# A decoder block's attention: units in pairs, with one stretch of each array form per pair

### What is the reference?

```
xn  = layernorm(x) * ln_g + ln_b
q   = xn @ w_q.T        # 16 heads of 64
k,v = xn @ w_kv.T       # one head of keys and of values for all
sim = (q * scale**1.5) @ (k * scale**0.5).T
sim = where(j > i, -max, sim)          # causal
out = softmax(sim) @ v                 # 256 x 256 per head
y   = layernorm(out @ w_out.T) * lno_g + lno_b
x   = x + layernorm(y)
```

### What was edited?

The six units of a sequence become three pairs, and a window handles a pair: scores of both units of the next pair, turning of this pair's first unit, both masks, a piece of projection, turning of the second unit, another piece, then values of both units. The masks leave the function of the scores. There are two probability buffers instead of three; ScalarE copies the turned blocks of each pair's first unit, VectorE of the second. The outputs of a pair lie in ps_o, and where that is full, in ps_t, and each is read out in the next window. The output projection goes into the ring bank, and its buffer ob is doubled. All engines' orders follow. Lines taken out in longer runs are marked by "..." here; they stand in the kernel above.

```diff
-            T_DVE = (1, 3)
+            WINDOWS = 3
...
-            pb = [sb(f"pb{i}", 1024, F32, ph) for i in range(3)]
+            pb = [sb(f"pb{i}", 1024, F32, ph) for i in range(2)]
...
+            def bank_out(u):
+                if u in FIRST:
+                    return ps_o[:] if u == 2 else ps_t[:, 0:512]
+                return ps_t[:, 0:256] if u == 3 else ps_o[:, 256:512] if u == 1 else ps_o[:, 0:256]
+            def at_out(u):
+                return FIRST.index(u) * 512 if u in FIRST else 1024 + (0, 1, None, 2, 3)[u] * 256
+            def pair(b, w):
+                return [(b + w // WINDOWS, w % WINDOWS * 2 + i) for i in range(2)]
...
                     def attend(b, slot):
...
+                        for w in range(WINDOWS):
+                            if exists(b, w + 1):
+                                for nb, nu in pair(b, w + 1):
+                                    weigh(nb, nu)
+                            if w == 0 and within(b, 2):
+                                power(rs_y, ve_y, "var_y", b + 2, "pow_y")
+                            if w == 0 and within(b, 3):
+                                gather(b + 3, 1 - slot)
+                            if w == 1 and within(b, 2):
+                                power(rs_x[slot], ve_x, "var_x", b + 2, "pow_x")
+                            if w == 1 and later(b, 1):
+                                power(rs_o, ve_o, "var_o", b - 1, "pow_o")
+                            if w == 2 and later(b, 1):
+                                power(rs_o, ve_o, "var_p", b - 1, "pow_p")
...
                     def attend(b, slot):
...
+                        for w in range(WINDOWS):
+                            following = pair(b, w + 1) if exists(b, w + 1) else []
+                            for nb, nu in following:
+                                largest(nb, nu)
+                            copy_turned(b, 2 * w + 1)
+                            if w == 0 and within(b, 2):
                                 feed_first(b + 2, slot)
-                            if u == 3 and within(b, 2):
+                            if w == 1 and later(b, 1):
+                                tail_first(dve, b - 1, 1 - slot)
+                            for nb, nu in following[0:1]:
+                                invert(nb, nu)
+                            if w == 0 and later(b, 2):
+                                tail_third(dve, b - 2, slot)
+                            if w == 1 and within(b, 2):
                                 feed_second(b + 2, slot)
...
+                            if w == 2 and within(b, 2):
                                 normalise(b + 2, slot)
+                            if w == 2 and later(b, 1):
+                                tail_second(dve, b - 1, 1 - slot)
+                            for nb, nu in following[1:2]:
+                                invert(nb, nu)
...
+                    def take_z(n, slot):
                         act.wait_ge(q["ring_made"], copied(n, 1))
+                        if later(n, 2):
+                            take_projection(n - 2, slot, 1)
                         act.activation(xf[:], ring[:, 0:W], ACT.Identity, scale=lng[:, 0:1], bias=lnb[:, 0:1]).then_inc(q["ring_read"], 1)
...
                         act.wait_ge(q["max_ready"], b * UNITS + (u + 1))
-                        if later(b, 1) or u >= 3:
-                            act.wait_ge(q["t_made"], b * UNITS + (u - 2))
+                        if later(b, 1) or u >= 2:
+                            act.wait_ge(q["t_made"], b * UNITS + (u - 1))
                         s = banks_of(u)
                         for j in range(heads):
                             c = slice(j * size, (j + 1) * size)
-                            last = act.activation(pb[u % 3][:, c], s[:, c], ACT.Exp, bias=neg[u % 2][:, j:j + 1],
+                            last = act.activation(pb[u % 2][:, c], s[:, c], ACT.Exp, bias=neg[u % 2][:, j:j + 1],
                                                   accum_out=tot[u % 2][:, j:j + 1])
                         last.then_inc(q["exp_done"], 1)
                     def copy_turned(b, u):
                         act.wait_ge(q["t_made"], b * UNITS + (u + 1))
-                        if later(b, 1) or u >= 2:
-                            act.wait_ge(q["pv_made"], b * UNITS + (u - 1))
                         act.activation(pt[u % 2][:], ps_t[:], ACT.Copy).then_inc(q["t_act"], 1)
...
+                    def take_out(b, w):
+                        act.wait_ge(q["pv_made"], b * UNITS + (2 * w + 2))
+                        if w == 0:
+                            if later(b, 1):
+                                act.wait_ge(q["proj_made"], b * 2)
+                            act.activation(ot[:, 1024:1536], ps_o[:], ACT.Copy).then_inc(q["o_read"], 2)
                         else:
-                            c = 1024 + (0, 1, None, 2, 3)[u] * 256
-                            act.activation(ot[:, c:c + 256], ps_o[:, 0:256], ACT.Copy).then_inc(q["o_read"], 1)
-                    def take_projection(b, h):
+                            for u in (2 * w, 2 * w + 1):
+                                c = at_out(u)
+                                act.activation(ot[:, c:c + (512 if u in FIRST else 256)], bank_out(u), ACT.Copy).then_inc(q["o_read"], 1)
+                    def take_projection(b, slot, h):
                         act.wait_ge(q["proj_made"], b * 2 + (2 - h))
...
+                        if later(b, 2) and h == 1:
+                            act.wait_ge(q["tail_own"], b * TAIL - (TAIL + 4))
+                        c = W if h == 1 else D
+                        act.activation(ob[slot][:, h * D:(h + 1) * D], ring[:, c:c + D], ACT.Copy).then_inc(q["proj_read"], 1)
+                    def window(b, slot, w):
+                        other, prep = 1 - slot, within(b, 1)
+                        if w > 0:
+                            take_out(b, w - 1)
+                        elif later(b, 1):
+                            take_out(b - 1, 2)
+                        if w == 0 and later(b, 1):
+                            take_queries(b, slot, 3)
+                        if w == 1 and prep:
+                            take_keys(b + 1, other)
+                        elif w == 1:
+                            take_projection(b - 1, other, 0)
+                        if w == 2 and prep:
+                            take_queries(b + 1, other, 1)
+                        copy_turned(b, 2 * w)
+                        if prep:
+                            if w == 0:
+                                take_z(b + 1, other)
+                            elif w == 1:
+                                take_queries(b + 1, other, 0)
                             else:
...
+                                take_queries(b + 1, other, 2)
+                        elif w == 0:
+                            take_projection(b - 1, other, 1)
+                        if exists(b, w + 1):
+                            for nb, nu in pair(b, w + 1):
+                                exponent(nb, nu)
...
+                    def mask(u):
+                        s = banks_of(u)
                         for par in range(2):
                             half = s[:, par * 512:(par + 1) * 512]
                             if u in FIRST:
...
                     def turn(b, u):
                         pe.wait_ge(q["norm_ready"], b * UNITS + (u + 1))
...
+                        if u % 2 == 1:
+                            pe.wait_ge(q["t_act"], b * WINDOWS + (u + 1) // 2)
+                        elif later(b, 1) or u >= 2:
+                            pe.wait_ge(q["t_dve"], b * WINDOWS + u // 2)
+                            pe.wait_ge(q["o_read"], b * UNITS + u)
...
                     def values(b, slot, u):
-                        wait_copied(pe, b, u)
-                        if later(b, 1) or u >= 1:
+                        copied = b * WINDOWS + (u // 2 + 1)
+                        pe.wait_ge(q["t_dve" if u % 2 else "t_act"], copied)
+                        if u % 2 == 0 and (later(b, 1) or u >= 2):
                             pe.wait_ge(q["o_read"], b * UNITS + u)
-                        v = vv[slot]
+                        v, o = vv[slot], bank_out(u)
...
-                    def project(b, h, after):
-                        pe.wait_ge(q["o_read"], b * UNITS + (6 if h == 0 else 5))
-                        wait_copied(pe, *after)
+                    def project(b, h):
+                        pe.wait_ge(q["o_read"], b * UNITS + UNITS)
+                        o = ring[:, W:W + D] if h == 1 else ring[:, D:W]
                         for p in range(PAIRS):
                             c = p * P if h == 0 else 1024 + p * P
-                            last = pe.matmul(ps_t[:, 0:D], ot[:, c:c + P], wo[:, p * D:(p + 1) * D], start=(p == 0), stop=(p == PAIRS - 1),
```

(159 more changed lines are left out.)

1 line of the change is left out of this document (removed).

### What does the profiler show before the change?

The page is one execution under the profiler, slowest core; times in us unless marked ns, Lnnn a source line. Parts: engine busy times, 40 slices in busy tenths (PEclk is TensorE's granted clock), DMA queues, the critical chain, the costliest instruction groups (busy, mean ns, idle before and its releaser), DMA issues. The chain is left out here.

```text
span 1038.7 us, 19778 instructions
## 1 busy us (share of the span) xinstructions
PE 907.8 (87%) x5848; PEld 703.8 (68%) x5848; DVE 613.5 (59%) x1827; ACT 536.0 (52%) x1682; POOL 372.6 (36%) x710
## 2 busy tenths in 40 slices
PE   3683507989999999999999999999869999999996
PEld 1353407879767777667767766777647888888885
DVE  6797684335456556666655667664547646446543
ACT  2435103333587777777776778777642333332422
POOL 4105156021266656655665665654440000000000
PEclk9895557998999999999999999999979999999999
DMA  9100016565500000000000000000000000000000
GB/s 313 59 1 0 0 39 201 167 180 158 171 9 6 7 6 7 5 0 5 5 5 5 5 5 0 6 2 1 1 1 1 1 11 11 11 10 10 1 11 20
DMA packets 39713, 37.80 MB, mean 36 GB/s; under 512 B 4992, under 2 KB 31456, under 8 KB 39264
## 3 DMA queue, kind: packets, MB, share of 16 engines
q1 hardware_dynamic: 37600, 32.81, 10.5%
q0 software_dynamic: 2048, 4.20, 1.3%
HBM read 26.77 MB, written 10.22 MB: 36 GB/s over the span
## 5 line engine op out<-in xcount | busy, mean ns | idle before, releaser
L785 POOL TENSOR_SCALAR pb<-pb,rec 128x128 f32<-128x128 f32 (+1 forms) x512 | 212.8, 434 | 116.2 <-DVE rec L970 115.4
L1045 ACT ACTIVATE pb<-ps_s,neg 128x128 f32<-128x128 f32 (+1 forms) x512 | 207.8, 430 | 46.5 <-DVE neg L961 46.5
L961 DVE TENSOR_REDUCE neg<-ps_s 128x4 f32<-128x1024 f32 (+1 forms) x96 | 116.6, 1214 | 86.5 <-PE ps_s L1195 48.2
L1045 ACT ACTIVATION_READ_ACCUMULATOR pb<-ps_s,neg 128x1 f32 x512 | 110.6, 216 | 0.0
L1187 PE MATMUL ps_s<-kt,qt 64*128 64x128 f32 (+1 forms) x1024 | 109.8, 343 | 0.9 <-DVE res L934 0.8
L1212 PE MATMUL ps_t<-ident,pb 128*128 128x128 f32 x768 | 100.4, 274 | 2.3 <-POOL pb L785 1.6
L1187 PEld LDWEIGHTS ps_s<-kt,qt 64*128 64x128 f32 x1024 | 75.1, 186 | 34.2 <-issue 25.6
L1212 PEld LDWEIGHTS ps_t<-ident,pb 128*128 128x128 f32 x768 | 87.9, 141 | 8.8 <-POOL pb L785 3.1
L1377 POOL TENSOR_TENSOR rs_out<-ve_out,neg_half 128x4 f32<-128x4 f32 x8 | 8.1, 1007 | 224.9 <-DVE ve_out L1446 224.9
L1054 ACT ACTIVATE pt<-ps_t 128x1024 f32<-128x1024 f32 x64 | 65.6, 1026 | 43.0 <-PE ps_t L1212 42.9
L1169 PE MATMUL ring<-xf,wq 128*128 128x256 f32 x256 | 68.9, 392 | 8.6 <-ACT vv L1030 6.9
(11 more groups left out here) (266 smaller groups left out, 1934.4 us busy)
## 6 DMA issues: line engine op xcount, KB each, us to landing
w1b<-in SPq DMA_DIRECT2D x46, 256.0 KB, 3.0
sorted_x<-zero SPq DMA_DIRECT2D x1, 2944.0 KB, 12.6
xin<-sorted_x SPq DMA_DIRECT2D x46, 64.0 KB
sorted_y<-res SPq DMA_DIRECT2D x46, 64.0 KB, 2.9
xs<-in SPq DMA_DIRECT2D x4, 512.0 KB, 6.1
w<-in SPq DMA_DIRECT2D x1, 2048.0 KB, 18.2
w<-in SPq DMA_DIRECT2D x2, 1024.0 KB, 8.2
out<-xs SPq DMA_DIRECT2D x8, 256.0 KB, 2.3
```

The source lines that it names most:

```text
L785: last = pool.tensor_scalar(v, v, rec[u % 2][:, j:j + 1], 1.0, ALU.mult, ALU.mult)
L961: dve.reduce_max(neg[u % 2][:, 0:heads], banks_of(u).rearrange("p (e k) -> p e k", e=heads), AX.X, negate=True).then_inc(q["max_ready"], 1)
L1045: last = act.activation(pb[u % 3][:, c], s[:, c], ACT.Exp, bias=neg[u % 2][:, j:j + 1], accum_out=tot[u % 2][:, j:j + 1])
```

### What were the times without the change?

| what | before |
|---|---|
| time, median of 3 | 1040.65 us |
| profiled execution, span | 1040.5 us, 1038.7 us |
| busy over the span: TensorE, VectorE, ScalarE, GpSimd | 907.8, 613.5, 536.0, 372.6 us |
| busy from 500 to 550 us (attention): TensorE, VectorE, ScalarE, GpSimd | 49.34, 33.51, 37.09, 29.16 of 50.00 us |
| granted TensorE clock from 500 to 550 us | 1.00 |
| eight turnings, start to the next start (515.31 to 516.18 us) | 0.87 us |
| eight heads' exponentials (507.89 to 510.80 us) | 2.91 us |
| largest of a unit's rows, VectorE, mean | 1.21 us |
| copy of turned blocks: ScalarE (mean), VectorE | 1.03, 1.22 us |

### What happened to the run time?

Change in run time: -0.94%.

The kernel after takes 1032.07 us (median of 4 runs, 1031.06 to 1032.4) against 1041.38 us for the kernel before on the same chip: a ratio of 0.9906, 95% interval 0.989 to 0.9922. The gain is 9.3 us where 24 us were forecast. The profiled execution took 1031.83 us, its span is 1030.0 us.

What follows compares the result with a forecast made beforehand. TensorE (28.4 us per sequence) and the loop through the exponentials (about 28 us) were taken as nearly equal bounds; with hold-ups 29.0 us, 1.55 us saved sixteen times, about 24 us, giving 1017 us, between 996 and 1042.

Steps and rivals of the forecast that it cites:

- 24 us: Whole kernel: forecast saving, 1.55 us less in each of sixteen attention sequences (30.57 us before, 29.0 us forecast).
- the loop: Per attention sequence: last exponential, next pair's second scores, turning and masks, ring operation and ScalarE's reading, exponentials; about 28 us.
- 29.0 us per sequence: Attention: forecast time of one sequence after the change, against 30.57 us before, saving 1.55 us.
- late weighings and inversions: Attention pairs: GpSimd's weighing of an eight-head unit (3.12 us) and VectorE's late inversions hold up a turning here and there.
- 0.14 us per change of array form: TensorE in attention: estimated cost of each switch between 64-row scores, full-array work and 64-column values; 1.3 us saved per sequence.
- 9 changes fewer: TensorE per sequence: array form changes fall from 18 to 9, saving 1.3 us.
- 0.9 us of waits for the ring: TensorE per sequence: time waiting for ScalarE to empty the ring, some 0.9 us, should go.
- forecast 28.4 us: TensorE per sequence: what is left of 30.57 us after fewer form changes (1.3 us) and ring waits (0.9 us) go.
- forecast 1017 us: Whole kernel: predicted time after the change, between 996 and 1042 us; chance 0.72 for faster by over 0.2%.
- The strongest way to the other side: Attention pairs: inversions and weighings a further microsecond late per pair, 32 us per sequence, about 1063 us; slower had chance 0.20.

### Why the prediction had the direction right and the size wrong

**The main cause.** The regrouping shortened TensorE's work, as forecast, but one new wait took most of that back: in each sequence's third pair TensorE stood idle for 1.81 us ahead of the next sequence's second scores, because ScalarE read their queries behind two copies of outputs. That is 27.1 us over the kernel, nearly three times the measured gain of 9.3 us. With that reading put ahead of the two copies and nothing else changed, the kernel took 1017.12 us instead of 1032.07 us, and the wait 1.03 us. With the dependence on the reading taken away (another unit's queries in its place) it took 1011.61 us, and 0.65 us of wait were left, for the exponential. So 1.16 us of the 1.81 us hang on the reading, 0.78 us of them on the order alone.

**The step that failed.** The prediction followed the loop "last exponential of a pair, second scores of the next pair (about 1.0 us)" and let the scores follow the exponential. In the first and the second window that is harmless, and TensorE does not wait there. In the third it is not the exponential that comes last: the second scores need a chunk of queries, and ScalarE, which takes its work in the program's order, had two output copies and that reading, 506.60 to 508.04 us, still ahead of it when the last exponential was done at 506.79 us. The loop had no term for this. Its 29.0 us per sequence stood 1.0 us above the loop's sum and 0.6 us above TensorE's, for late weighings and inversions; the measured sequence took 29.73 us in the loop, and two of them 31.3 us.

**The sum that held, with its count off.** The prediction took 0.14 us per change of array form and 9 changes fewer, 1.3 us per sequence, and 0.9 us of waits for the ring. Pulling two neighbouring values stretches apart in the new kernel added 0.26 us for two more changes, 0.13 us each, so the price held. The count did not: the kernel before has 21 changes and not 18, since the keys and the two output projections stand between values and scores, so 12 went, and at 0.13 us that is an estimated 1.6 us. The turnings, behind which the waits for the ring lay, became 0.88 us shorter. The masks became 0.40 us shorter, a term that the prediction did not have and whose cause no run shows. Without the long wait TensorE's sum is thus lower than the forecast 28.4 us for a sequence: 29.56 us less 2.04 us (4.00 us for the held pair of scores, 1.96 us for the others) is 27.5 us. The Trainium skill's page "TensorEngine Tiling (Array Packing)", under Key Properties, has it that a change of the tiling mode drains TensorE. This case's traces agree in so far as a change costs time, 0.13 us; that it is a drain no row shows.

**Luck.** That the kernel with the reading put first takes just the forecast 1017 us does not prove the forecast: there TensorE's own work is 0.9 us per sequence shorter than forecast, and that makes room for a wait of 1.03 us that was not forecast.

**Left out altogether.** The falls of the clock: after two of the fifteen waits the granted clock went to 0.50, and those two sequences took 1.6 us more each. And the 24 us were sixteen equal savings of 1.55 us (24.8 us, to be exact), while only the 14 sequences in the middle repeat themselves: at the beginning the attention took 1.9 us more than before, to fill the pairs, and at its end 2.5 us less.

**The strongest way to the other side** was late inversions and weighings, at 1063 us. They did not set the pace: between 300 and 720 us TensorE's timeline shows no idle time above 0.2 us but the waits ahead of these scores, all for ScalarE's reading. The idle time came from the engine that empties the banks.

**The turning ahead of the masks**, the other half of the change, was priced only as part of the loop. With both masks put first again the kernel took 1036.49 us and a sequence 30.29 us instead of 29.73 us; the second turning then waits 0.25 us for ScalarE's copy of the first in two pairs of a sequence.

### What carries over to other kernels?

When work is regrouped so that one engine runs in longer stretches, list for each stretch every semaphore that its first instruction waits on, and find in the other engine's own order what stands ahead of each; the one that looks like the long chain (here the exponential) need not be the last. A read of a bank that was full 4 us ago is best put ahead of work that nobody waits for yet. Changes of array form on TensorE are worth collecting where it is the busiest engine: 0.13 us each here.

### What did the runs show of the hardware that was not expected?

- A wait of TensorE of 1.80 or 1.81 us, repeated every 29.7 us, was followed by a fall of the granted clock from 1.00 to 0.50 (2.4 to 1.2 GHz) in two cases of fifteen; TensorE had been busy for 0.51 of the 2.00 us from 415 us, ran at 0.50 from 418 to 420 us and at 1.00 again from 422 us on, and each fall cost 1.6 us. With waits of 1.54, 1.45, 1.03 and 0.65 us in four variants of the kernel no sequence up to 720 us shows one. The Trainium skill's page "TensorE: Matmul & The Clock Gate" (Part 1) says that the clock is given by how busy TensorE has been of late, which agrees as far as TensorE stood idle ahead of both falls; why these two waits and not the thirteen equal ones stays open.
- Two queued copies by ScalarE start 0.48 and 0.26 us apart though each lasts 0.68 and 0.47 us (506.60, 507.08, 507.34 us): the next begins before the one ahead has ended.
